# An attention and mixture-of-experts layer on one core: the shared expert's quarters moved into TensorE's waits and to the end, the final gathers rebuilt, and fewer weight loads in the first stage

## The diff under test

The shared quarters 0 and 1 are cut into single products that stand between the last block's steps; quarters 2 and 3 run after the last expert. The pairs of experts are shifted by one (expert 31 and expert 0 are single). The first gather waits for the experts down to 3, the next two for those down to 1. Tokens sit in the partitions so that a gather's partition reads eight consecutive rows. ScalarE's queue, not SyncE's, stores the last rows. Results are stored in pairs of blocks. Three loads of weights move from the first stage into the expert stage.

```diff
-EARLY = 7
-REST_AT = (6, 10)
+EARLY = 5
+REST_AT = {0: ("w2", 2), 3: ("w13", 5), 6: ("w2", 3), 9: ("w13", 6), 12: ("w13", 7)}
...
-EARLY_OUT = 3 * PAIRS
+EARLY_OUT = 2 + 3 * (PAIRS - 1)
+ALL_YO = 3 * PAIRS + 2
...
-        SG = [bank[6 + q][:, :].rearrange("p (a s) -> p a s", a=2) for q in range(2)]
+        SG = [bank[q][:, :].rearrange("p (a s) -> p a s", a=2) for q in (3, 2)]
...
+        def first_of(m):
+            return 2 * m + 1
+        def second_of(m):
+            return 2 * m + 2
...
             for g in range(EARLY):
                 load_w13(g)
-                if g % 2 == 0 and g // 2 < W2L - 1:
+                if g % 2 == 0 and g // 2 < W2L - 2:
                     load_w2(g // 2)
...
                 if r == 0:
                     sp.wait_ge(row_out[0], 16 * EARLY_OUT)
-                    sp.wait_ge(s["f_yo"], 3 * PAIRS + 2)
-                    store_last(1)
                     sp.wait_ge(s["fixed"], fixes)
-                if r >= 2:
-                    sp.wait_ge(row_out[r - 1], 32)
-                rows = ranked[K - 1 - r].rearrange("(h b p) c -> p h b c", h=2, p=P)
...
+                if r == 1:
+                    sp.wait_ge(row_out[1], 48)
+                if r == K - 1:
+                    sp.wait_ge(row_out[2], 32)
+                rows = ranked[K - 1 - r].rearrange("(p b) c -> p b c", p=P)
+                if r < K - 2:
+                    sp.dma_start(G[r], rows).then_inc(gathered[r], 16)
+                elif r == K - 2:
+                    for h in range(2):
+                        sp.dma_start(G[r][:, 4 * h:4 * h + 4, :], rows[:, 4 * h:4 * h + 4, :]).then_inc(third_gathered[h], 16)
                 else:
                     for c in range(SUMS_DVE):
-                        sp.dma_start(home[:, :, c, :], rows[:, :, c, :]).then_inc(last_gathered[c], 16)
+                        sp.dma_start(G[r][:, 2 * c:2 * c + 2, :], rows[:, 2 * c:2 * c + 2, :]).then_inc(last_gathered[c], 16)
...
+            single_out(0, 1, 1, row_out[0])
             for m in range(PAIRS):
+                one, two = expert(first_of(m)), expert(second_of(m))
+                settled = row_out[0] if m < PAIRS - 1 else row_out[1]
...
+            single_out(E - 1, PAIRS + 2, ALL_YO, row_out[2])
...
             rows_to_sbuf(0, 0)
-            shared_silu(3)
             for e in range(E):
...
+            for c in range(2, 4):
+                shared_silu(c)
+            act.wait_ge(s["f_yo"], ALL_YO)
+            store_last(act, 1)
...
-                act.wait_ge(s["tile_ready"], q + 1)
-                act.dma_start(ov[:, SUMS_DVE + q:SUMS_DVE + q + 1, :], total[:, q:q + 1, :]).then_inc(act_out_done, 16)
+                if q % 2:
+                    act.wait_ge(s["tile_ready"], q + 1)
+                    act.dma_start(ov[:, SUMS_DVE + q - 1:SUMS_DVE + q + 1, :], total[:, q - 1:q + 1, :]).then_inc(act_out_done, 16)
...
                 if e == 0:
-                    picks_of_pair(0)
-                if e % 2 and e + 1 < E:
-                    picks_of_pair(e // 2 + 1)
+                    picks_of_single(0)
+                if e % 2 == 0 and e // 2 < PAIRS:
+                    picks_of_pair(e // 2)
+                if e == E - 2:
+                    picks_of_single(E - 1)
...
             def logits(b, j):
+                if b == B - 1:
+                    pe.wait_ge(s["base_ready"], B - 1)
+                    pe.wait_ge(s["sh_in"], 32)
+                    for h in range(HC):
+                        shared_part(0, 0, h)
                 pe.wait_ge(s["hT_ready"], HC * (b + 1))
...
+                if b == B - 1:
+                    shared_part(0, 1, 0)
                 pe.wait_ge(s["onehot_done"], b + 1)
...
+            shared_part(0, 1, 1)
+            pe.wait_ge(s["base_ready"], B)
+            shared_part(1, 0, 0)
             pe.wait_ge(s["picked_done"], B)
...
+            for h in range(1, HC):
+                shared_part(1, 0, h)
+            for h in range(HC):
+                shared_part(1, 1, h)
+            pe.wait_ge(s["big_done"], 1)
...
+            shared_down(0)
...
             rows_to_channels(0, 0, second(0))
-            pe.wait_ge(s["halves_done"], 2)
-            pe.wait_ge(s["extras_done"], 1)
-            pe.wait_ge(s["slot_top_done"], 1)
-            shared_gate_up(3)
+            shared_down(1)
             for e in range(E + 1):
...
+            for c in range(2, 4):
+                for a in range(2):
+                    for h in range(HC):
+                        shared_part(c, a, h)
```

More of the change, by code:

```diff
@@ L190, in xattn_moe @@
         row_out = [sem(f"row_out{r}") for r in range(3)]
-        gathered = [sem(f"gathered{r}") for r in range(K - 1)]
+        gathered = [sem(f"gathered{r}") for r in range(K - 2)]
+        third_gathered = [sem(f"third_gathered{h}") for h in range(2)]
         last_gathered = [sem(f"last_gathered{c}") for c in range(B - SUMS_DVE)]
@@ L213, in run, with store_last @@
                         stage(n - lag, (n - lag) % 2)
+        def first_of(m):
+            return 2 * m + 1
+        def second_of(m):
+            return 2 * m + 2
+        def store_last(queue, m):
+            lo, hi = (E // 2, E) if m == 0 else (0, E // 2)
+            for o in range(2):
+                p, a = (P - 1, 1) if o == 0 else (0, 0)
+                queue.dma_start(last_rows[lo:hi].rearrange("(g m o) c -> g m o c", g=1, o=2)[:, :, o, :],
+                                w13_all[p:p + 1, lo + o:hi:2, a].rearrange("p e a f -> p e (a f)")).then_inc(last_stored[m], 16)
         block = ctx.enter_context(nc.Block())
@@ L259, in load_rows @@
                     .then_inc(xg_in[i % XB], 16)
[L261 to L266, removed]
             for i in range(XB):
@@ L276, in _ @@
                     load_rows(i + XB)
[L277 to L282, removed]
+                if i in REST_AT:
+                    kind, g = REST_AT[i]
+                    if kind == "w2":
+                        load_w2(g)
+                    else:
+                        if g == W13L - 1:
+                            for a in range(2):
+                                sp.wait_ge(zeroed[a], 16 * E // ZEXP)
+                        load_w13(g)
                 if i == E // 2 + 2:
                     sp.wait_ge(s["f_yo"], 3 * E // 4)
-                    store_last(0)
+                    store_last(sp, 0)
             sp.wait_ge(s["overflow_done"], 2)
@@ L333, in _ @@
                       allow_small_or_imprecise_dtypes=True).then_inc(s["consts"], 1)
-            pool.iota(picks[:, :, 8:8 + K], [[T, B], [B * T, K]], base=-OUTSIDE, channel_multiplier=1).then_inc(s["pickno_ready"], 1)
+            pool.iota(picks[:, :, 8:8 + K].rearrange("p (h c) k -> p h c k", h=2), [[1, 2], [2, B // 2], [B * T, K]], base=-OUTSIDE,
+                      channel_multiplier=B).then_inc(s["pickno_ready"], 1)
             pool.wait_ge(s["tri_set"], 1)
@@ L371, in _, with single_out @@
             pool.sem_inc(s["fixed"], 1)
+            def single_out(i, asked, yo_count, settled):
+                pool.wait_ge(s["pick_ready"], asked)
+                pool.wait_ge(s["f_yo"], yo_count)
+                scatter_out(expert(i), main(expert(i)), settled)
+                scatter_out(expert(i), extra(expert(i)), settled)
+            single_out(0, 1, 1, row_out[0])
             for m in range(PAIRS):
[L374 to L377, removed]
+                one, two = expert(first_of(m)), expert(second_of(m))
+                settled = row_out[0] if m < PAIRS - 1 else row_out[1]
+                pool.wait_ge(s["pick_ready"], m + 2)
                 pool.wait_ge(s["f_yo"], 3 * m + 2)
-                scatter_out(even, main(even), row_out[0])
+                scatter_out(one, main(one), settled)
                 pool.wait_ge(s["f_yo"], 3 * m + 3)
[L381 to L386, removed]
+                scatter_out(two, main(two), settled)
+                pool.wait_ge(s["f_yo"], 3 * m + 4)
+                scatter_out(two, extra(two), settled)
+            single_out(E - 1, PAIRS + 2, ALL_YO, row_out[2])
             pool.wait_ge(s["overflow_done"], 1)
@@ L394, in _ @@
                 pool.wait_ge(row_out[0], 16 * EARLY_OUT)
+                pool.wait_ge(row_out[1], 48)
                 for m in range(PAIRS):
-                    scatter_out(expert(2 * m), extra(expert(2 * m)), late_out)
+                    one = expert(first_of(m))
+                    scatter_out(one, extra(one), late_out)
                 pool.wait_ge(late_out, 16 * PAIRS)
@@ L508, in shared_silu @@
                     act.activation(act_s[:, c - 2, :], SG[c - 2][:, 0, :], ACT.Silu).then_inc(s["sh_s"], 1)
-            for c in range(3):
+            for c in range(2):
                 shared_silu(c)
@@ L531, in free_rows @@
             def free_rows(m):
[L532 to L535, removed]
+                one, two = expert(first_of(m)), expert(second_of(m))
+                act.wait_ge(s["f_yo"], 3 * m + 2)
```

(151 more changed lines are left out.)

30 lines of the change are left out of this document (15 added, 15 removed).

## What the kernel has to compute

```python
# B, T, C = 8, 128, 256; 32 experts, 4 picks a token, inner size 128
x = x + wkv(time_decay, time_first, layernorm(x), ctx)      # a scan over time
h0 = layernorm(x)
h = rmsnorm(h0, 1e-6) * norm_w                              # (1024, 256)
scores = softmax(h @ gate_w.T)
topk_w, topk_ids = top_k(scores, 4); topk_w /= topk_w.sum()
# capacity of an expert: 2 * 1024 * 4 / 32 = 256 rows
buf[expert, pos] = h[token]
g, u = split(einsum(buf, w13)); eo = (silu(g) * u) @ w2     # per expert
routed[token] += eo[expert, pos] * topk_w
shared = (silu(h @ sh_gate) * (h @ sh_up)) @ sh_down
out = x + h0 + routed + shared
```

## Where the time went without the edit

| what | value |
|---|---|
| time, median of 3 runs | 172.45 us (172.17 to 172.7) |
| profiled execution | 172.53 us, span 170.8 us |
| busy TensorE / VectorE / ScalarE / GpSimd | 134.1 / 118.3 / 90.3 / 84.4 us |
| TensorE busy in 100 to 120 us, and in 120 to 140 us | 19.94 and 20.00 us of 20 |
| TensorE busy in 147 to 160 us | 7.52 us of 13 |
| granted TensorE clock, 57 to 147 us / 147 to 160 us / 160 to 171 us | 1.00 / 0.80 / 0.93 |
| DMA share 57 to 66 us / 70 to 80 us / 147 to 160 us | 1.08 / 0.67 / 0.69 |
| gathers at the end, issue to landing | 9.1 us (three of 1 MB), 5.7 us (four of 256 KB) |
| last four copies of ScalarE, starts | 165.74, 166.59, 167.41, 168.21 us, a store between each two |

### Profiler output for the unedited kernel

The page is one execution under the profiler, slowest core; times in us unless marked ns, Lnnn a source line. Parts: engine busy times, 40 slices in busy tenths (PEclk is TensorE's granted clock), DMA queues, the critical chain, the costliest instruction groups (busy, mean ns, idle before and its releaser), DMA issues.

```text
span 170.8 us, 2865 instructions
## 1 busy us (share of the span) xinstructions
PE 134.1 (79%) x740; PEld 114.2 (67%) x740; DVE 118.3 (69%) x421; ACT 90.3 (53%) x262; POOL 84.4 (49%) x104
## 2 busy tenths in 40 slices
PE   0244797977977757987989999999999999942991
PEld 0222576756757645765868988988999899732770
DVE  1399999999999748333698778878775786402570
ACT  3622885675674553115546879879765775000002
POOL 8100005675575677720056776777766677760000
PEclk9999999999999999999999999999999999996599
DMA  4999999999999999586455899977753521149976
GB/s 111 296 394 420 421 413 413 372 377 372 369 375 372 375 369 384 207 253 190 132 186 185 251 355 282 375 212 235 231 176 99 189 85 49 63 139 333 354 251 223
DMA packets 35553, 46.49 MB, mean 272 GB/s; under 512 B 3065, under 2 KB 31429, under 8 KB 35532
## 3 DMA queue, kind: packets, MB, share of 16 engines
q1 hardware_dynamic: 31056, 37.16, 64.6%
q0 software_dynamic: 3888, 8.53, 13.9%
q10 hardware_dynamic: 588, 0.53, 0.9%
HBM read 27.95 MB, written 20.48 MB: 284 GB/s over the span
## 4 chain that ended last, share of the span: by engine, by line
PE 46%; DVE 27%; DMA 9%; issue 8%; ACT 6%; POOL 2%; ACTq 1%; POOLq 0%; DVEq 0%
PE bank L993 19%; PE bank L1010 10%; DMA w_all<-rows_out 7%; DVE S L610 6%; PE bank L956 5%; PE bank L979 5%; DVE ND L623 3%; PE bank L1057 2%; DVE R L640 2%; DVE DR L633 2%; POOL rows_out L367 2%; DVE ekv L604 1%; DMA rows<-in_L_ffn_norm_w_dram 1%; DMA rows_out<-w_all,pick_idx 1%; DVE st L651 1%
## 5 line engine op out<-in xcount | busy, mean ns | idle before, releaser
L367 POOL DMA_INDIRECT rows_out<-w_all,pick_idx x49 | 48.3, 986 | 30.9 <-DVE w_all L833 13.9
L353 POOL DMA_INDIRECT rows_in<-n_row,slot_all x32 | 32.0, 999 | 36.9 <-DVE slot_all L704 28.6
L993 PE MATMUL bank<-xT,w_all 128*128 128x128 f32 (+2 forms) x256 | 41.0, 303 | 1.9 <-ACT xT L516 1.4
L993 PEld LDWEIGHTS bank<-xT,w_all 128*128 128x128 f32 x256 | 35.6, 191 | 4.1 <-issue 3.8
L516 ACT ACTIVATE xT<-bank,nws 128x256 f32<-128x256 f32 x64 | 26.8, 472 | 11.5 <-PE bank L979 10.3
L1010 PE MATMUL bank<-w_all,act_t 128*128 128x256 f32 x92 | 25.5, 384 | 0.7 <-DVE act_t L827 0.7
L827 DVE TENSOR_TENSOR act_t<-sg,bank 128x256 f32<-128x256 f32 x32 | 13.4, 418 | 13.2 <-ACT sg L521 13.2
L1010 PEld LDWEIGHTS bank<-w_all,act_t 128*128 128x128 f32 x92 | 15.6, 190 | 2.3 <-issue 1.3
L521 ACT ACTIVATE sg<-bank 128x256 f32<-128x256 f32 x32 | 12.2, 382 | 8.8 <-PE bank L993 8.2
L979 PE MATMUL bank<-ident,xg 128*128 128x128 f32 x92 | 15.2, 273 | 0.8 <-issue 0.8
L979 PEld LDWEIGHTS bank<-ident,xg 128*128 128x128 f32 x92 | 11.9, 141 | 4.1 <-issue 1.2
(11 more groups left out here) (140 smaller groups left out, 240.8 us busy)
## 6 DMA issues: line engine op xcount, KB each, us to landing
w_all<-in_L_ffn_w_dram SPq DMA_DIRECT2D x12, 1024.0 KB, 14.8
rows_in<-w_all SPq DMA_DIRECT2D x8, 1056.0 KB, 12.8
xg<-rows_in SPq DMA_DIRECT2D x32, 264.0 KB, 3.6
w_all<-rows_out SPq DMA_DIRECT2D x3, 1024.0 KB, 9.1
w_all<-rows_out SPq DMA_DIRECT2D x4, 256.0 KB, 5.7
rows_out<-w_all,pick_idx POOLq DMA_INDIRECT x49, 4.5
x_all<-in_x_dram SPq DMA_DIRECT2D x1, 768.0 KB, 5.8
v_all<-in_ctx_dram SPq DMA_DIRECT2D x1, 768.0 KB, 8.1
```

Of the source, the lines that this page charges most:

```text
L353: pool.indirect_dma_start(rows_in, bass.IndirectOffsetOnAxis(ap=slot_all[:, b, k:k + 1], axis=0), n_row[:, b, :], None)\
L367: pool.indirect_dma_start(rows_out, bass.IndirectOffsetOnAxis(ap=pick_idx[:, e, a:a + 1], axis=0), yo[e][:, a, :], None, bounds_check=PICK ...
L993: last = nc.tensor.matmul(FG[j][:, a, lo:lo + slots], w13_all[:, expert(e), h, a, :], xT[:, j, h, lo:lo + slots], start=(h == 0), stop=(h ...
```

## Expected

Bounds: row scatter, load and transposes at the start, TensorE's expert products from about 90 to 147 us, then four 1 MB gathers. Gains 0.8 + 1 + 0.5 = 2.3 us, some lost to VectorE: 170.5 us, range 168.3 to 172.3.

## Measured

New time over old: 0.975, so faster.

The kernel after takes 168.25 us (median of 4 runs, 167.77 to 168.66); the kernel before took 172.31 us beside it. The ratio is 0.975, with a 95% interval of 0.9705 to 0.9795: 4.1 us faster. The profiled execution took 168.31 us, with a span of 166.6 us (before: 172.53 and 170.8 us). Times are medians of all runs, while ratios leave out the runs that fell into the chip's slower state.

The account below looks back on a forecast made before the run.

Parts of the forecast that it names:

- the first gather's at the end: At the end: the first gather starts nearly 3 us before 150.62 us, of which only about 1 us arrives.
- the net of the start: Between attention and experts: earlier rows and a removed quarter, less slow TensorE products, make the start 0.8 us earlier.
- The paired stores: At the end: two stores by ScalarE instead of four save about 0.5 us.
- The two shared quarters at the end: At the end: moving two shared quarters there costs nothing, since TensorE waits for the gathers.
- a clock loss: At the first experts: TensorE, idle before the first rows, may begin at a slow pace, taking back about 1 us.
- earlier rows: At the start: despite later last slots, the first expert's rows come about 1 us earlier.
- the quarter taken from behind the transposes: Behind the first transposes: a 1.89 us quarter goes, replaced by two down products, gaining 0.8 to 1 us.
- The emptier queues: At the start: three 1 MB loads leave the stage; landing and loading rows together take an estimated 2 us less.
- The delay of the last slots: At the start: two shared products before the last block's logits make the last slots 0.7 to 1.2 us later.
- The loss to VectorE's wait for three experts' rows: At the first expert: VectorE's longer wait loses some of the 2.3 us sum; no separate size given.
- The way to slower: Late logits and slow TensorE at first experts cost 2 us, gathers return nothing: 173.3 us; chance of slower 0.14.

## Afterwards

### Why the forecast was right about the side and short by half

The prediction was 170.5 us, 1.9 us faster; measured were 168.25 us and 4.1 us. Both places were the right ones. Two terms were sized too small, the first gather's at the end and the net of the start, and the time fell just outside the range of 168.3 to 172.3 us.

**The main cause, at the end: the first gather's place.** With only this gather held back until the scatters of experts 2 and 1 had landed, the stretch from the last expert's down products to the end took 23.86 us (before 23.95, after 21.33), and the kernel 170.86 us instead of 168.25. Up to TensorE's last product that stretch was 20.08 us (before 20.15, after 17.91), so the gather's place brings about 2.2 us of the 2.6 us gained there. The step that failed reads that of the 3 us by which this gather is earlier "only about 1 us of this arrives", since the other 3 MB still have to wait for expert 1 and to stream. It went out 5.15 us earlier (145.47 for 150.62 us). The others do wait, but they waited before as well: the second goes out at 151.06 us now, and the first three went out from 150.62 us before. By 151 us the first has landed (5.0 to 5.2 us from issue to landing), so what is left from then on is 3 MB and three ranks' sums instead of 4 MB and four. With the gather held, the last landing came 2.0 us later (164.48 for 162.48 us). Holding it also sent the last gather later (157.73 for 152.64 us); what that adds was not separated.

**The paired stores** were priced at 0.5 us, and the profiles are in keeping with that. From TensorE's last product to the end it took 3.8 us before and 3.7 us with the loads moved alone, both with single stores; with stores in pairs it took 3.4 us in the kernel after and in four of the five others, and 3.8 us with the first gather held. The stores were not tried by themselves, so this is a comparison and no test.

**The two shared quarters at the end** were priced at nothing, and that held as far as the profile shows: behind them TensorE still waited 1.27 us for the second gather.

**At the start, a clock loss was charged that did not come.** The prediction summed 1 us for earlier rows and 0.8 to 1 us for the quarter taken from behind the transposes, and took 1 us back for a slow TensorE, net 0.8 us. Measured: first gate products 2.3 us earlier, last down products 1.6 us earlier. The granted clock stayed at 1.00 and the first gate products took 1.56 us, as before, and TensorE waited only 0.90 us for the first rows. The charge was a real danger all the same. With the weight loads put back, TensorE waited 2.42 us, the granted clock fell to 0.50 and the same products took 2.92 us; five unused products in that wait brought 1.6 us back at the last down products. That matches the Trainium skill, TensorE: Matmul & The Clock Gate, Part 1 (the HAM clock gate): the array runs at 1.2 or 2.4 GHz depending on how busy TensorE has lately been; here the ratio is 2.92 to 1.56.

**The emptier queues did what was said of them, and more was needed from both halves of the change than the sum shows.** From the end of the last block's first scatter to the first row load it took 4.05 us before and 1.67 us after; with the loads back 3.20 us. The DMA share of 57 to 66 us was 1.08 before, 0.41 after and 1.08 with the loads back. The Trainium skill, DMA: Bandwidth & Descriptors, section "Issuing engines are not separate DMA queues", says that transfers issued by SyncE and by GpSimd run on the same DMA engines and interleave, and the trace agrees. But the loads moved alone gave nothing (172.94 us, ratio 1.0034), since TensorE was busy with shared quarters. The rest of the change with the loads left in place brought the last down products to 148.00 us, later than the 146.85 us before. Together they reach 145.27 us. Adding terms one by one hides that: each half removes the wait that the other half would have run into.

**The delay of the last slots** was forecast at 0.7 to 1.2 us and measured at 0.85 us. It did not set the start: with those products taken out of the last block's steps the scatter and the load came 0.8 us earlier, the first transposes started at 73.56 us (73.52 with them), and the ratio was 0.9753 against 0.975. The last down products came 0.48 us earlier there, so a cost of some tenths later on is not ruled out.

**The loss to VectorE's wait for three experts' rows** was not seen: the second expert's gate products kept the whole lead of 2.3 us. What was lost, 0.7 us, was lost later. From the second expert's gate products to the last down products it took 65.5 us before and 66.2 us after. In the two kernels with the loads back it took 65.7 and 65.4 us, in the five with the loads in the expert stage 65.7 to 66.6 us. That hints at the moved loads, but the two groups touch at 65.7 us and the waits are not named by the trace, so the cause stays open.

**The way to slower** that was named, late logits and a slow TensorE at the first experts, is what the kernel with the loads back shows: without the emptier queues the last down products came 1.15 us later than in the kernel before. Even so that kernel took 170.99 us, a ratio of 0.991, since its end kept its gain (21.20 us). The start did not go that way because the loads left the stage in the same change.

### What to carry to other kernels

When transfers and their sums end a kernel, count the bytes and sums that are still to come at the moment when the last dependence clears. Here one gather of four, sent 5 us earlier, took about 2 us off the end although the second went out no earlier. When a change frees an engine and a queue that wait for the same thing, price the halves together and each alone: here either half alone brought the last down products no earlier (147.02 and 148.00 us for 146.85), and both together 1.6 us. Before moving work out of an engine's wait, see how long the engine then stands idle, and what the next work takes at the lower clock.

### What the runs showed of the hardware that was not expected

A wait of 2.42 us at the start was followed by a granted clock of 0.50, while waits of 0.90 us (kernel after) and 1.51 us (shared products moved) in the same place were not. At the end, filling a wait of 2.95 us with unused products kept the clock at 1.00, yet returned only 0.4 us: TensorE then waited another 1.20 us for the next gather.

In the first stage the granted clock of a profile can't be read alone. The same 16 shared product instructions took 5.58 us in a profile that shows 1.00 from 57 to 70 us (the kernel before), and 5.53 us in one that shows 0.50 from 57 to 66 us and 0.58 from 66 to 70 us (shared products moved). There the two profiles' clocks differ and the durations do not, so the durations are the safer sign of TensorE's pace.
